# Fused cross-attention and mixture-of-experts block: one written order per engine, named PSUM banks, and routing weights spread by DMA

**Trace summary.** How to read it: one execution, slowest core, us unless ns; L and a number is a source line. 1 busy time by engine, 2 the same in 40 slices (tenths; PEclk the granted TensorE clock), 3 DMA queues, 4 the chain that set the end, 5 groups by cost and what they waited for, 6 DMA issues and landing times.

```text
span 190.6 us, 3128 instructions
## 1 busy us (share of the span) xinstructions
PE 179.8 (94%) x1094; PEld 136.8 (72%) x1094; DVE 136.9 (72%) x388; ACT 93.8 (49%) x162; POOL 36.0 (19%) x59
## 2 busy tenths in 40 slices
PE   6949899959989999999999999999999999999993
PEld 5717584426546889889555989887379888989883
DVE  3579997695567899997642999977028968853853
ACT  3237389639856331249868122497562234532220
POOL 4659601960320004402000000500000200000000
PEclk9999999996999999999999999999999999999999
DMA  5996000000000000000100000000100000010001
GB/s 150 255 224 156 2 3 0 0 2 0 5 0 0 0 3 2 0 0 3 55 0 0 3 0 0 2 3 2 55 0 3 0 0 3 0 57 0 3 0 55
DMA packets 11409, 5.00 MB, mean 26 GB/s; under 512 B 4913, under 2 KB 11281, under 8 KB 11393
## 3 DMA queue, kind: packets, MB, share of 16 engines
q1 hardware_dynamic: 10736, 4.24, 9.0%
q10 hardware_dynamic: 656, 0.56, 1.0%
HBM read 3.74 MB, written 1.05 MB: 25 GB/s over the span
## 4 chain that ended last, share of the span: by engine, by line
PE 84%; DVE 10%; ACT 2%; issue 2%; POOL 1%; DVEq 0%
PE bank L706 17%; PE bank L792 10%; PE bank L682 9%; PE bank L684 9%; PE bank L683 9%; PE bank L671 6%; PE bank L775 6%; PE bank L690 4%; PE bank L763 4%; PE bank L713 3%; DVE neg_max L556 3%; DVE xn L485 3%; PE bank L807 2%; ACT q_st L419 1%; PE bank L755 1%
## 5 line engine op out<-in xcount | busy, mean ns | idle before, releaser
L455 ACT ACTIVATE silu<-bank 128x512 f32<-128x512 f32 x36 | 21.5, 598 | 50.0 <-PE bank L684 47.3
L706 PEld LDWEIGHTS bank<-wd_sb,hid 128*128 128x128 f32 x288 | 35.8, 191 | 1.7 <-issue 0.2
L706 PE MATMUL bank<-wd_sb,hid 128*128 128x128 f32 x288 | 36.5, 275 | 0.0
L505 DVE TENSOR_TENSOR hid_u<-bank,silu 128x512 f32<-128x512 f32 (+1 forms) x33 | 22.1, 669 | 13.8 <-PE bank L684 12.6
L556 DVE TENSOR_REDUCE neg_max<-bank 128x4 f32<-128x308 f32 x64 | 26.7, 466 | 7.1 <-PE bank L763 7.1
L428 ACT ACTIVATE probs<-bank 102x512 f32<-102x512 f32 (+1 forms) x48 | 25.6, 608 | 8.8 <-PE bank L775 5.9
L510 DVE TENSOR_TENSOR hid<-bank,hid_u 128x512 f32<-128x512 f32 (+1 forms) x33 | 22.3, 675 | 1.1
L319 POOL TENSOR_SCALAR var_eps<-mean_var 128x4 f32<-128x4 f32 x8 | 1.8, 228 | 103.0 <-DVE mean_var L475 103.0
L775 PE MATMUL bank<-q_st,k_bd 128*102 128x512 f32 (+1 forms) x48 | 17.6, 437 | 0.5 <-ACT q_st L419 0.5
L763 PE MATMUL bank<-k_bd,q_st 128*128 128x308 f32 x64 | 16.4, 323 | 0.2
L682 PE MATMUL bank<-x2t_hi,wg_hi 128*128 128x512 f32 x36 | 16.4, 456 | 0.0
(11 more groups left out here) (110 smaller groups left out, 297.5 us busy)
## 6 DMA issues: line engine op xcount, KB each, us to landing
x_sb<-in_x SPq DMA_DIRECT2D x3, 256.0 KB, 6.1
out_y<-y_sb SPq DMA_DIRECT2D x3, 256.0 KB, 2.3
wg_sb<-in_gate SPq DMA_DIRECT2D x1, 512.0 KB, 4.7
wu_sb<-in_up SPq DMA_DIRECT2D x1, 512.0 KB, 4.5
wd_sb<-in_down SPq DMA_DIRECT2D x1, 512.0 KB, 4.1
out_y<-y_sb SPq DMA_DIRECT2D x2, 128.0 KB, 1.9
wk_sb<-in_wk ACTq DMA_DIRECT2D x1, 224.0 KB, 4.8
v_mask<-in_v_mask SPq DMA_DIRECT2D x1, 192.0 KB, 5.4
```

The costliest lines, as they stand in the source:

```text
L455: nc.scalar.activation(silu[:, u % 2], bank("gate", b, g)[:], ACT.Silu).then_inc(silu_done, 1)
L505: nc.vector.tensor_tensor(hid_u[:, u % 2, tok], bank("up", n, p)[:, tok], silu[:, u % 2, tok], ALU.mult).then_inc(hid_u_done, 1)
L706: ins = nc.tensor.matmul(acc_of(n, t)[:, t * D:(t + 1) * D], hid[:, u % 3, t * P:(t + 1) * P], wd_sb[:, p], start=(p == 0 and first), stop ...
```

**Timings so far.**

- median of 3 runs: 194.29 us (192.74 to 194.98)
- the profiled execution: time, span: 192.42 us, 190.6 us
- TensorE (PE) busy: 179.8 us, 94% of the span, 1094 matmuls
- VectorE (DVE) busy: 136.9 us, 72%
- ScalarE (ACT) busy: 93.8 us, 49%
- GpSimd (POOL) busy: 36.0 us, 19%
- chain that ended last: PE 84%, DVE 10%, ACT 2%, issue 2%, POOL 1%

**Reference program.**

```python
x = x + xattn(layernorm(x), ctx)      # q, k, v with bias, softmax over 77 keys, 16 heads of 8
flat = layernorm(x)
logits = flat @ router_w.T
topk_scores, topk_idx = top_k(logits + router_bias, 2)
combine[n, topk_idx] += softmax(topk_scores)
up_all, gate_all = flat @ up_proj, flat @ gate_proj          # for all 16 experts
hidden = silu(gate_all) * up_all
out = einsum('nk,nkd->nd', combine, hidden @ down_proj)
x = x + out + (silu(flat @ sh_gate.T) * (flat @ sh_up.T)) @ sh_down.T
```

**Change tried.** Each engine gets an order of its own (PE_ORDER, ACT_ORDER, DVE_ORDER, POOL_ORDER and SP_ORDER), and each step of TensorE that fills a PSUM bank names it (`@k`). Semaphores count by kind of step in place of by bank. The `sel` matrix and its 32 matmuls go; `comb_t` holds the weights of an expert in one partition each, and SyncE issues, for each expert and batch, a DMA that reads this row 64 times and writes it to 64 partitions of `spread`. The combine weights are transposed without the split in two parts. The warm-up is 24 matmuls of 256 columns where it was 18 of 512. The intermediate `x2` and the output tile are kept in `x_sb`; several tiles get a second buffer, `silu` and `hid_u` a third.

```diff
-WARM = 18
 EPS = 1e-5
+WARM = 24
+PE_ORDER = """
+            k0@0 v2@1 xt0@2 k3@3 k2@0 v3@4 k1@5 q0@2 v1@3 v0@0 place_q0@2 place_q0@1 place_q0@0
+            sq0@2 place_q0@5 xt1@1 sq0@2 sq0@3 sq0@5 sq0@0 sq0@4 q1@1 sq0@2 sq0@3 sq0@5 sq0@0 sq0@4
+            sq0@2 sq0@3 place_q1@1 place_q1@5 sq0@0 sq0@4 sq0@1 place_q1@2 place_q1@3 sq1@0 sq1@5
+            sq1@2 sq1@3 sq1@0 sq1@1 max0@4 sq1@5 sq1@2 sq1@3 sq1@0 sq1@1 sq1@5 sq1@2 st0@4 st0@3
+            st0@0 sq1@1 st0@4 sq1@5 st0@3 sq1@2 st0@0 st0@4 weigh0@5 st0@4 st0@2 st0@0 xt2@3 st0@4
+            weigh0 st0@4 xt3@0 q2@3 weigh0 place_q2@3 place_q2@0 place_q2@5 place_q2@3 max1@0 den0@4
+            sq2@5 sq2@3 sq2@2 sq2@1 inv0@4 sq2@5 sq2@3 st1@0 st1@2 st1@4 sq2@1 sq2@5 st1@0 sq2@3
...
+            down2 up2@1 router3@4 gate3@5 down2 up3@5 down2 gate3@4 down2 up3@5 comb3@1 gate3@2
+            down2 up3@2 gate3@5 down3 up3@5 down3 gate3@2 down3 up3@2 down3 gate3@5 down3 up3@5
+            gate3@2 up3@5 down3 gate3@2 down3 up3@2 gate3@5 up3@2 down3*2
+            """
+ACT_ORDER = """
+            ctx_rep1 ctx_rep0 ctx_rep2 ctx_rep3 k0 xt0 k3 k2 k1 q0 place_q0*4 xt1 split_gate0 q1
+            split_up0 place_q1*4 max0 st0*11 xt2 st0 xt3 q2 den_copy0 place_q2*4 max1 inv0 st1*12
...
+DVE_ORDER = """
+            moments0 norm0 split_wq0 k0 moments1 xt0 k3 v3 k2 k1 v2 q0 v0 norm1 sq0 v1 moments2 xt1
+            sq0*7 q1 sq0*8 sq1 place_max0 sq1*2 split_router0 sq1*12 norm2 sq1 moments3 place_max1
...
+SP_ORDER = "spread0*8 store0 spread1*8 store1 spread2*8 spread3 store2 spread3*7 store3"
...
-        comb_st = sb("comb_st", [P, T, P], F32R)
-        comb_t = sb("comb_t", [P, B * S], F32R)
-        silu = sb("silu", [P, 2, S])
-        hid_u = sb("hid_u", [P, 2, S])
-        hid = sb("hid", [P, 3, S])
-        y_sb = sb("y_sb", [P, 2, T, D])
+        comb_t = sb("comb_t", [E, 2, S])
+        spread = sb("spread", [P, NP, S])
+        silu = sb("silu", [P, NS, S])
+        hid_u = sb("hid_u", [P, NS, S])
+        hid = sb("hid", [P, NS, S])
...
-        for kind, b, g in PLAN:
-            for use in ([("gate", b, g), ("up", b, g), ("spread", b, g)][:3 if g > 0 else 2] if kind == "unit" else
-                        [(kind, b, g)] if kind in SINGLE else []):
-                k = len(uses) % 6
-                before[use] = last_on[k]
-                last_on[k] = use
-                filled[k] += 1
-                bank_of[use], count_of[use] = k, filled[k]
-                uses.append(use)
-
...
+        bank_of, before, last_on = {}, {}, [None] * 6
+        for kind, b, part, k in PE_PLAN:
+            if k is not None:
+                bank_of[kind, b, part] = banks[k]
+                before[kind, b, part] = last_on[k]
+                last_on[k] = kind, b, part
+
+        def bank(*step):
+            return bank_of[step]
...
+            def spread_weights(b, pair):
+                if pair == 0:
+                    sp.wait_ge(comb_t_ready, ACT_N["comb", b, 0])
+                if b > 0:
+                    sp.wait_ge(hid_ready, (b - 1) * NU + pair + 2)
+                for a in range(2):
+                    e = 2 * pair + a
+                    sp.dma_start(spread[a * F:(a + 1) * F, pair], comb_t[e:e + 1, b % 2].unsqueeze(1).to_broadcast([1, F, S]))\
+                        .then_inc(spread_landed[pair], 16)
+
+            def store(n):
                 for k, tok in enumerate(shares((n + 1) * NU - 1)):
                     sp.wait_ge(y_ready, n + 1 + k)
                     tiles = slice(tok.start // P, tok.stop // P)
-                    sp.dma_start(out[n].rearrange("(t p) d -> p t d", p=P)[:, tiles], y_sb[:, n % 2, tiles])\
-                        .then_inc(out_done[n % 2], 16)
-            sp.wait_ge(out_done[0], 16 * (B // 2))
-            sp.wait_ge(out_done[1], 16 * (B // 2 + 1))
+                    sp.dma_start(out[n].rearrange("(t p) d -> p t d", p=P)[:, tiles], x_sb[:, n, tiles])\
+                        .then_inc(out_done, 16)
+
+            for kind, b, part, _ in steps(SP_ORDER):
+                if kind == "store":
+                    store(b)
+                elif kind == "spread":
+                    spread_weights(b, part)
+            sp.wait_ge(out_done, 16 * (B + 1))
...
                 elif kind == "comb":
-                    copy_bank(comb_t[:, b * S:(b + 1) * S], "comb", b, 0, done=comb_t_ready)
+                    if b >= 2:
+                        for landed in spread_landed:
+                            act.wait_ge(landed, 32 * (b - 1))
+                    act.wait_ge(comb_ps, PE_N["comb", b, 0])
+                    nc.scalar.activation(comb_t[:, b % 2], bank("comb", b, 0)[0:E, 0:S], ACT.Copy)\
+                        .then_inc(comb_t_ready, 1)
...
-                chain(nc.vector.tensor_tensor(combine[:], picked[:, :, 0], picked[:, :, 1], ALU.add))
-                chain(nc.vector.tensor_copy(comb_st[:, :, 0:E], combine[:]))
-                nc.vector.tensor_tensor(comb_st[:, :, QUAD:QUAD + E], combine[:],
-                                        comb_st[:, :, 0:E].bitcast(F32), ALU.subtract).then_inc(comb_st_ready, 1)
...
+                elif kind == "hid_u":
+
+                    u = b * NU + part + 1
+                    if u >= NS:
+                        dve.wait_ge(hid_ready, u - NS + 1)
+                    dve.wait_ge(silu_done, u + 1)
+                    dve.wait_ge(up_ps, u + 1)
+                    for tok in shares(u):
+                        nc.vector.tensor_tensor(hid_u[:, u % NS, tok], bank("up", b, part + 1)[:, tok],
+                                                silu[:, u % NS, tok], ALU.mult).then_inc(hid_u_done, 1)
+                elif kind == "hid":
+
+                    u = b * NU + part
+                    if u >= NS:
+                        dve.wait_ge(down_done, u - NS + 1)
+                    if part == 0:
+                        dve.wait_ge(silu_done, u + 1)
+                        dve.wait_ge(up_ps, u + 1)
+                        nc.vector.tensor_tensor(hid[:, u % NS], bank("up", b, 0)[:], silu[:, u % NS], ALU.mult)\
+                            .then_inc(hid_ready, 1)
+                    for k, tok in enumerate(shares(u) if part > 0 else []):
+                        dve.wait_ge(hid_u_done, b * NP + part + k)
+                        dve.wait_ge(spread_landed[part - 1], 32 * (b + 1))
+                        nc.vector.tensor_tensor(hid[:, u % NS, tok], spread[:, part - 1, tok],
+                                                hid_u[:, u % NS, tok], ALU.mult).then_inc(hid_ready, 1)
...
-                if p > 0:
-
-                    ps, ready = take("spread", n, p)
-                    if p == 1:
-                        pe.wait_ge(comb_t_ready, n + 1)
-                    nc.tensor.matmul(ps[:], sel[:, 2 * p - 2:2 * p].rearrange("p e f -> p (e f)"),
-                                     comb_t[:, tok], start=True, stop=True).then_inc(ready, 1)
-
...
-                nc.tensor.matmul(pd[:], warm[:, 0:P], warm[:], start=True, stop=True)
+                nc.tensor.matmul(acc[:, 0:2 * P], warm[:, 0:P], warm[:], start=True, stop=True)
...
-                        pe.wait_ge(sel_ready, 1)
+                    ps = take(*step)
+                    pe.wait_ge(comb_st_ready, DVE_N["combine", b, 0])
+                    for t in range(T):
+                        ins = nc.tensor.transpose(ps[0:E, t * P:(t + 1) * P], combine[:, t], ident)
+                    ins.then_inc(comb_ps, 1)
```

More of the change, by code:

```diff
@@ new lines, with steps @@
+POOL_ORDER = """
+            root0 place0 place2 place3 place1 k_bd2 k_bd1 k_bd0 k_bd3 root1 k_bd2*3 k_bd0*3 k_bd1*3
+            x_bo0 split_gate0 x_bo1 k_bd3*3 split_up0 root2 x_bo2 root3 x_bo3 midroot0 midroot1
+            midroot2 midroot3
+            """
+SP_ORDER = "spread0*8 store0 spread1*8 store1 spread2*8 spread3 store2 spread3*7 store3"
+def steps(order):
+    seen, plan = {}, []
+    for word in order.split():
+        word, _, bank = word.partition("@")
+        word, _, times = word.partition("*")
+        kind, b = word[:-1], int(word[-1])
+        for _ in range(int(times or 1)):
+            part = seen.get((kind, b), 0)
+            seen[kind, b] = part + 1
+            plan.append((kind, b, part, int(bank) if bank else None))
+    return plan
@@ L19, in build, with counts @@
+def counts(plan):
+    seen, count = {}, {}
+    for kind, b, part, _ in plan:
+        seen[kind] = seen.get(kind, 0) + 1
+        count[kind, b, part] = seen[kind]
+    return count
 def build(nc, x, ctx_t, wq, bq, wk, wv, wo, bo, router_t, router_bias, up, gate, down,
-          sh_gate_t, sh_up_t, sh_down_t, consts, v_mask_c, out, wv_rows):
+          sh_gate_t, sh_up_t, sh_down_t, consts, v_mask_c, out, C1):
     B, S, D = x.shape
@@ L38, in build @@
     NU = NP + 1
+    NPB = 8
+    NS = 3
     SCALE = float(HD) ** -0.5
-    assert D == P and GK == KC[-1][1] and 2 * F == P and HG * HD == QUAD
+    assert D == P and 2 * F == P and HG * HD == QUAD
```

(247 more changed lines are left out.)

585 lines of the change are left out of this document (222 added, 363 removed).

**After the run.** Slower: a run takes 103.7% more time than it did.

The kernel with the change takes 394.79 us (394.35 to 394.87, four runs) against 194.63 us before (192.74 to 195.21): the ratio is 2.037, with a 95% interval of 2.024 to 2.050. It takes twice as long.

The account below looks back on a forecast made before the run. The prediction took TensorE to bound the middle of the kernel, from 50 us on. Its sum was 194.3 - 7.5 - 4.5 - 0.5 + 1.5 = 183.3, rounded to 183 us, range 177 to 191.

Parts of the forecast that it names:

- the charge of 1.5 us for the new path of the weights: In the last batch, transposes, copy, DMA and product take nearly 5 us against about 4 available; 1.5 us added.
- The other side: Weight DMAs: reads from one partition serialise, 4.8 us each, 307 us for 64; kernel ends near 355 us; slower 0.14.
- The selection matmuls, 7.5 us: On TensorE's chain: removing 32 selection matmuls at 0.24 us to the next instruction saves 7.5 us.
- The 1.9 us of TensorE work in a unit: In each unit: issuing a pair of weight DMAs costs 0.9 us against about 1.9 us of TensorE work.
- The early idle time, 4.5 us: From 10 to 15 and 30 to 50 us: separate engine orders recover 4.5 us of TensorE idle time and low clock.
- the warm-up, 0.5 us: At the start: a shorter warm-up lets key projections start up to 1 us sooner; 0.5 us counted.

**Why the prediction was wrong.**

The prediction was 183 us, 177 to 191. Measured were 394.79 us.

**What decided the outcome.** Each of the 64 DMAs that spread the routing weights reads one row of 2 KB from one SBUF partition 64 times. Those reads queue at one place: a DMA takes 4.25 us, all four batches 272 us, and VectorE waits 203.9 us for the weights. With the same DMAs reading 64 different partitions the kernel took 191.31 us. With four source partitions next to each other it took 452.79 us, and with four that lie four apart 210.66 us. So what limits is a group of neighbouring source partitions and not the copy, the destination or the issue. With these DMAs put into the old order in place of the selection matmuls the kernel took 374.69 us, so they bring 180 of the 200 us; the other 20 come from the new orders, which start the first DMA 8 us later and leave longer gaps between the batches.

**The step that failed: the charge of 1.5 us for the new path of the weights.** The prediction took the DMA's time from the nearest row in size, a store of 128 KB from SBUF that lands in 1.9 us. That row matched in bytes and in queue, but it reads 128 partitions once each. For this transfer the matching property was where it reads, and no row of before shows a DMA with one source partition. The term was 1.5 us; the difference between the full change and the same orders without DMAs is 394.8 - 189.9 = 205 us. This term was not the only one that missed: without the slow reads the time is 189.86 us (no weight DMAs) or 191.31 us (64 source partitions), and not 183.

**The other side was named with nearly the right mechanism, and given a chance of 0.14 for slower.** It had the reads of one partition serialise, where the runs show the limit on a group of neighbours. It put 64 DMAs of 4.8 us behind the first 50 us and came to 355 us. The transfers took less, 272 and not 307 us, but the first could only start at 73 us. A batch's weights also can't follow the last batch's at once, since its routing stands behind units that wait for the earlier weights: 42 us of gaps, and 6 us of end. 73 + 272 + 42 + 6 = 393. The step missed there is that the transfers don't form one row of 64. The Trainium skill, in "SBUF — State Buffer", section "Door 1: The DMA port swizzle", states that partitions 0 to 3 and 32 to 35 share one of 16 ports and gives 27.6 GB/s for a transfer on partitions 0 to 3. The traces agree that neighbours share a limit: 25 GB/s from partitions 0 to 3 and 101 from four groups; no run here reads partitions 32 to 35. An estimate from its figure is 131,072 B / 27.6 GB/s = 4.7 us a DMA; measured were 4.25 us, or 31 GB/s, from one partition, which is above the page's figure, and the measurement decides.

**The selection matmuls, 7.5 us: within what was measured.** The 32 matmuls that go were priced at the 0.24 us to the next instruction, not at the 395 ns of their row; 32 x 0.24 is 7.7 and not 7.5, a small slip. With the matmuls alone left out the kernel took 188.18 us, where the kernel before took 194.2 beside it: 6.0 us, and the interval reaches from 3 to 7.6. The 1.9 us of TensorE work in a unit, against which the issues were set, is low as well: six matmuls of 0.24 and 0.89 us of down matmuls make 2.3. Nothing hangs on that.

**The early idle time, 4.5 us, and the warm-up, 0.5 us: not gained.** The prediction had the new orders fill part of TensorE's idle time between 10 and 15 us and between 30 and 50 us. The new orders without any weight DMA took 189.86 us, 1.7 us more than the old order without the matmuls. The idle time was moved rather than filled: in the kernel whose DMAs read 64 partitions TensorE is busy 19.1 us from 30 to 50 us, where it was 17.8 before at the same clock of 0.91, but from 10 to 30 us it is busy 15.3 us where it was 16.1, and in the first 50 us together 42.6 against 42.5. VectorE was already busy 18.8 of the 20 us from 10 to 30 us and is busy 19.7 with the new orders. The shorter warm-up did let the key projections start sooner, at 6.3 us for 7.5 in the new orders without DMAs, but the first query projection starts at 10.4 for 10.5. The first weights are ready for spreading at 71 us in the new orders and at 63 in the old one; work of later batches has moved ahead of them. That costs nothing when spreading is free, and 8 us when the chain of DMAs starts with it.

**What bounds the kernel: right for before, not for after.** TensorE, 94% busy before, was taken as the limit that stays. After, it is busy 58% and the chain of weight DMAs is the limit. The low clock (0.734 on average, 0.65 in a stretch of transfer, 1.00 from 230 to 244 us, where TensorE is busy throughout) follows from the waits and doesn't cause them: in the kernel whose DMAs read 64 partitions the mean clock is 0.991. It does lengthen the work behind a stretch a little: from 136 to 140 us it is 0.50, and a matmul of the chain takes 0.43 us there, where it takes 0.24 at full clock.

**What to carry to other kernels.**

Price a DMA inside SBUF by the partitions it reads, not by its bytes alone (all of these DMAs write 64 partitions, so the writing side is not tested): one row sent to 64 partitions costs 4.25 us for 128 KB, where a selection matmul of 0.24 us on TensorE fed both experts of a pair. If a broadcast by DMA is wanted, let one DMA read from different groups of partitions (four groups: 1.30 us a DMA) or from many (64 partitions: 0.65 us). No run here produces the right weights in such a way, and even with reads from 64 partitions the kernel took 191.31 us, more than the 188.18 us of the old order without the selection matmuls. And when an idle engine's time is counted as a gain of reordering, look first whether the engines that release it are full in the same stretch.

**What the runs showed of the hardware.**

Adding DMA engines doesn't help at a busy source: 16 engines on one partition reach 31 GB/s with packets of 1076 ns, and 4 engines on four neighbouring partitions 25 GB/s with packets of 298 ns. Once three such DMAs wait, the issue itself takes 4.8 us in place of 0.46. The store of a finished batch, on the same queue, can also stand behind them: the longest took 13.3 us to land, where the median is 2.3.

A DMA whose source pattern has an outer count of 4 kept about 4 of 16 engines at work (two tenths of DMA share).

A VectorE instruction of 0.19 us can take 2 us beside GpSimd. In the new orders without DMAs the first cast of the row maxima ends within 0.05 us of a subtraction on GpSimd (start, duration; VectorE, then GpSimd):

```profile
26.33 1.96 DVE L639 CAST max_st<-neg_max 128x64 fp32r<-128x64 f32 x1
```
```profile
25.58 2.66 POOL L429 TENSOR_TENSOR wu_lo<-hid_u,wu_hi 128x1152 fp32r<-128x1152 f32 x1
```

In the kernel before, the same cast takes 0.19 us at 25.13 us, with GpSimd idle, and 1.72 us at 39.99 us, where it again ends with a subtraction on GpSimd:

```profile
25.13 0.19 DVE L567 CAST max_st<-neg_max 128x64 fp32r<-128x64 f32 x1
...
39.99 1.72 DVE L567 CAST max_st<-neg_max 128x64 fp32r<-128x64 f32 x1
```
```profile
39.06 2.61 POOL L381 TENSOR_TENSOR wu_lo<-wu_sb,wu_hi 128x1152 fp32r<-128x1152 f32 x1 [0.29 <-ACT wu_hi L448]
```

So a part of VectorE's busy time from 10 to 30 us is waiting of this kind, 1.8 us in the first of these casts. The Trainium skill, in "SBUF — State Buffer", section "SBUF: two separate sides", says that VectorE, in a two-port mode or with two SBUF inputs, and GpSimd share a port pair as an exclusive lock, which the one that starts first holds for its whole instruction. These rows agree with such a lock, though they don't show in which mode the cast runs, and no run here takes the GpSimd instruction away.
